# Routing and shared expert of the first expert layer in one stage

**Trace summary.** How to read it: one execution, slowest core, us unless ns; L and a number is a source line. 1 busy time by engine, 2 the same in 40 slices (tenths; PEclk the granted TensorE clock), 3 DMA queues, 4 the chain that set the end, 5 groups by cost and what they waited for, 6 DMA issues and landing times. The chain is left out here.

```text
span 1851.9 us, 38305 instructions
## 1 busy us (share of the span) xinstructions
PE 1357.4 (73%) x13394; PEld 1157.5 (63%) x13395; DVE 1063.2 (57%) x3369; ACT 645.8 (35%) x1598; POOL 592.8 (32%) x619
## 2 busy tenths in 40 slices
PE   0439687895579999197956356999964269999983
PEld 0439564774459999186745245777654159999982
DVE  8991444334723433382399934777535946666656
ACT  0001232211304444033767344666412034444430
POOL 5450000000616776214500021111102166777760
PEclk9999998898559999598988777999855589999995
DMA  1000001002017887751156685544103217878846
GB/s 50 1 1 2 18 1 35 23 18 95 1 39 233 256 261 216 157 152 37 50 227 259 256 267 178 164 150 154 37 4 144 91 60 249 256 258 258 240 139 228
DMA packets 126295, 243.72 MB, mean 132 GB/s; under 512 B 21888, under 2 KB 95128, under 8 KB 123858
## 3 DMA queue, kind: packets, MB, share of 16 engines
q1 hardware_dynamic: 110426, 211.54, 35.7%
q0 software_dynamic: 15360, 29.54, 4.4%
q10 hardware_dynamic: 376, 0.88, 0.1%
HBM read 184.22 MB, written 70.11 MB: 137 GB/s over the span
## 5 line engine op out<-in xcount | busy, mean ns | idle before, releaser
L1273 POOL DMA_INDIRECT ex_xg<-moe_rows,moe_idcols x160 | 171.9, 1075 | 90.9 <-ACT ex_y L1365 64.6
L1751 PE MATMUL bi_ps<-positions,bi_spread 64*32 64x128 f32 x4128 | 142.5, 294 | 63.0 <-ACT bi_spread L1761 47.7
L1279 POOL DMA_INDIRECT moe_picked<-ex_y,moe_tocols x160 | 162.5, 1016 | 61.4 <-issue 46.6
L1751 PEld LDWEIGHTS bi_ps<-positions,bi_spread 64*32 64x32 f32 x4128 | 122.0, 117 | 83.7 <-ACT bi_spread L1761 57.7
L1308 PE MATMUL ex_pg<-ex_xT,ex_w 128*128 128x128 f32 x1280 | 171.4, 278 | 0.0
L1308 PE MATMUL ex_pl<-ex_xT,ex_w 128*128 128x128 f32 x1280 | 170.8, 277 | 0.0
L1320 PE MATMUL ex_py<-moe_wd,ex_mid 128*128 x640 | 164.8, 380 | 1.2 <-DVE ex_mid L1412 0.7
L1308 PEld LDWEIGHTS ex_pg<-ex_xT,ex_w 128*128 128x128 f32 x1280 | 158.2, 194 | 0.1
L1308 PEld LDWEIGHTS ex_pl<-ex_xT,ex_w 128*128 128x128 f32 x1280 | 157.5, 194 | 0.0
L2180 ACT ACTIVATE a_pr<-a_sc,a_nm 128x257 f32<-128x257 f32 x256 | 115.5, 500 | 100.0 <-DVE a_nm L2136 99.8
L412 PE MATMUL s_ps<-s_x,s_q 64*64 64x32 f32 x1024 | 66.4, 311 | 105.0 <-DVEq L360 103.7
(11 more groups left out here) (362 smaller groups left out, 2778.1 us busy)
## 6 DMA issues: line engine op xcount, KB each, us to landing
ex_w<-in_m_w SPq DMA_DIRECT2D x160, 515.0 KB, 4.6
a_bt<-attn_bias SPq DMA_DIRECT2D x64, 516.0 KB, 5.9
attn_bias<-bi_T SPq DMA_DIRECT2D x14, 2322.0 KB, 8.2
out_yg<-moe_picked SPq DMA_DIRECT2D x32, 256.0 KB, 4.2
pj_yg<-moe_picked SPq DMA_DIRECT2D x24, 240.0 KB, 5.8
moe_wd<-in_m_down SPq DMA_DIRECT2D x1, 3840.0 KB, 11.7
ex_xg<-moe_rows,moe_idcols POOLq DMA_INDIRECT x160, 4.7
moe_picked<-ex_y,moe_tocols POOLq DMA_INDIRECT x160, 4.1
```

The source lines that it names most:

```text
L1273: nc.gpsimd.indirect_dma_start(xg[t % R][:], None, m.table, bass.IndirectOffsetOnAxis(idcols[:, t:t + 1], 0), bounds_check=m.NTOK - 1, oob ...
L1279: nc.gpsimd.indirect_dma_start(m.picked, bass.IndirectOffsetOnAxis(tocols[:, t:t + 1], 0), y[t % RY][:], None, bounds_check=m.K * m.NTOK - ...
L1751: last = nc.tensor.matmul(ps[s % 4][g * MB:(g + 1) * MB, i // 3, (i % 3) * NBK:(i % 3 + 1) * NBK], spread[s % 2][rw, c, i], pos[rw, table, ...
```

**Timings so far.**

| what | value |
|---|---|
| median of 3 runs | 1849.57 us |
| the profiled execution, its own time | 1853.7 us |
| its span in the profile | 1851.9 us |
| PE busy over the span | 1357.4 us (73%) |
| DVE busy over the span | 1063.2 us (57%) |
| ACT, POOL busy over the span | 645.8 us (35%), 592.8 us (32%) |
| PE busy and granted clock, 350 to 430 us (input stage) | 80.00 of 80 us, clock 1.00 |
| PE, DVE, POOL busy and granted clock, 450 to 500 us (routing) | 15.51, 46.85, 21.65 of 50 us, clock 0.50 |
| PE, DVE, POOL busy and granted clock, 500 to 547 us (routing) | 44.26, 9.64, 10.37 of 47 us, clock 0.50 |

**Computes.**

```python
h = h + _L0_ffn_ref(_layernorm(h, axis=-1), ...)

def _L0_ffn_ref(x, gate_w, fc1_w, fc1_b, geglu_mult, fc2_w, fc2_b, s_fc1_w, s_fc1_b, s_geglu_mult, s_fc2_w, s_fc2_b):
    xt = x.reshape(-1, d)
    logits = xt @ gate_w.T
    scores = jax.nn.softmax(logits, axis=-1)
    topk_w, topk_idx = jax.lax.top_k(scores, TOPK)                         # E = 15, TOPK = 3
    topk_w = topk_w / (jnp.sum(topk_w, axis=-1, keepdims=True) + 1e-20)
    comb = jnp.zeros((T, E), xt.dtype).at[jnp.arange(T)[:, None], topk_idx].add(topk_w)
    ...
    y = jnp.einsum("etd,te->td", yexp, comb)                              # the 15 routed experts
    hs = xt @ s_fc1_w.T + s_fc1_b                                          # the shared expert, FS = 512
    xs, gs = (hs[..., :FS], hs[..., FS:])
    as_ = jax.nn.gelu(gs, approximate=False) * xs * s_geglu_mult
    ys = as_ @ s_fc2_w.T + s_fc2_b
    return (y + ys).reshape(s, b, d)
```

**Patch.**

`moe0_input_phase` and the routing of the first layer become one stage, `shared_routing_phase`. All images are normalised, transposed and sent through the gate first; then TensorE runs the shared expert while DVE does the routing. ACT evicts both halves of the first product, and the second product too; GpSimd multiplies the halves and adds the result to `h`. The first products of the next image are issued before the second product of this one. TensorE's one-hot products come in after images 3, 4 and 5; four buffers of them lie in the memory of the normalised rows `xn`. The bias product comes last. All loops are unrolled. The second layer keeps its own routing function, without one subtraction that it did not use. Tile declarations and the DVE operations that are as before are cut to `...`; the functions that the lines with a minus stand for are printed above.

```diff
--- before.py
+++ after.py
@@ -713,133 +713,353 @@
-def moe0_input_phase(nc, h, ident, m, lg):
...
+def shared_routing_phase(nc, h, ident, m, comb, te, idcols, tocols, wcols, wd):
     FC = FS // P
+    E, K, M, C = m.E, m.K, m.M, m.C
+    PAIR = 2 * K * ETILE
+    SPLIT = TS // 16 * 16
+    with Phase(nc, "mr") as ph:
         sb, sem = ph.sb, ph.sem
+        xn, xT = sb("xn", [TS, NT, D]), sb("xT", [P, KC, B, SP])
         gw = sb("gw", [P, KC, E])
         w1, w2 = sb("w1", [P, KC, 2 * FS]), sb("w2", [P, FC, D])
         cols = sb("cols", [P, 3, FC])
+        gl, mid = [sb(f"gl{q}", [P, FC, SP]) for q in range(2)], [sb(f"mid{q}", [P, FC, SP]) for q in range(2)]
+        ys = [sb(f"ys{q}", [TS, IT, D]) for q in range(2)]
         norm = Norm(ph)
...
+        pa, px = ph.ps("pa", 2), ph.ps("px", 2)
+        plog, prank = ph.ps("plog"), ph.ps("prank")
+        py = [ph.ps(f"py{q}") for q in range(2)]
+        pid, pc = plog[:, 0, 0:2 * M], prank[0:TS, 0, BANK - E:BANK]
...
         block = ph.block()
+        GT, GB, HOTS = NT // 4, NT // 2, NT * D // (2 * PAIR)
+        xn_flat = xn[:].rearrange("p t d -> p (t d)")
+
+        def hot_p(g):
+            o = g % HOTS * 2 * PAIR
+            return xn_flat[:, o:o + PAIR].rearrange("p (t k e) -> p t k e", t=2, k=K)
+
+        def hot_t(g):
+            o = g % HOTS * 2 * PAIR + PAIR
+            return xn_flat[:, o:o + PAIR].rearrange("p (t k z m) -> p t k z m", t=2, k=K, z=2)
...
         @block.sync
         def _(sp):
+            sp.dma_start(gw[:], m.A["gate"]).then_inc(g_in, 16)
+            for dst, name in ((w1, "s_w1"), (w2, "s_w2"), (cols, "s_cols")):
                 sp.dma_start(dst[:], m.A[name]).then_inc(w_in, 16)
+            for dst, name in ((desc, "desc"), (real, "real"), (padslot, "padslot"), (iot, "tile_no"), (tri, "tri"),
+                              (count, "count"), (tok, "tok")):
+                sp.dma_start(dst[:], m.A[name]).then_inc(c_in, 16)
+            for b in range(B):
+                sp.wait_ge(xn_ready, b + 1)
+                for rows in (slice(0, SPLIT), slice(SPLIT, TS)):
+                    sp.dma_start(m.rows[b * IT:(b + 1) * IT].rearrange("t p d -> p t d")[rows],
+                                 xn[rows, b * IT:(b + 1) * IT]).then_inc(rows_out, 16)
+            sp.dma_start(b2[:], m.A["b2"]).then_inc(b2_in, 16)
+            sp.dma_start(wd[:], m.A["down"]).then_inc(wd_in, 16)
+            sp.wait_ge(zeroed, 1)
+            for k in range(K):
+                sp.dma_start(m.by_pick[k].rearrange("(b s) d -> b s d", b=B)[:, S], zero[:]).then_inc(cleared, 16)
+            sp.wait_ge(cleared, 16 * K)
+            sp.wait_ge(wd_in, 16)
+            sp.wait_ge(rows_out, 16 * 2 * B)
 
+        @block.gpsimd
+        def _(pool):
+            G = nc.gpsimd
+            G.memset(ones[:], 1.0).then_inc(ones_set, 1)
+            G.memset(zero[:], 0.0).then_inc(zeroed, 1)
+            pool.wait_ge(w_in, 16 * 3)
+            for f in range(FC):
+                G.tensor_scalar(w2[:, f, :], w2[:, f, :], cols[:, 2, f:f + 1], 1.0, ALU.mult, ALU.mult).then_inc(w2_ready, 1)
+
+            def middle(b):
+                for f in range(FC):
+                    pool.wait_ge(l_ready, b * FC + f + 1)
+                    pool.wait_ge(g_ready, b * FC + f + 1)
+                    G.tensor_tensor(mid[b % 2][:, f], mid[b % 2][:, f], gl[b % 2][:, f], ALU.mult).then_inc(mid_ready, 1)
+
+            middle(0)
+            for b in range(B):
+                if b + 1 < B:
+                    middle(b + 1)
+                for u in range(IT):
+                    pool.wait_ge(ys_ready, b * IT + u + 1)
+                    G.tensor_tensor(h[:, b * IT + u, :], h[:, b * IT + u, :], ys[b % 2][:, u], ALU.add).then_inc(y_done, 1)
+            pool.wait_ge(y_done, B * IT)
 
         @block.vector
         def _(dve):
             V = nc.vector
             own = Own(dve, own_v)
             norm.statistics(nc, dve, own, h)
+            for t in range(NT):
+                last = norm.scale_tile(nc, t, h, xn[:, t, :])
+                if t % IT == IT - 1:
+                    last.then_inc(xn_ready, 1)
+            dve.wait_ge(c_in, 16 * 7)
+            dve.wait_ge(lg_ps, B)
+            own(V.tensor_copy(lg[:], plog[0:TS, 0, 0:NT * E].rearrange("p (t e) -> p t e", t=NT)))
...
+            V.tensor_tensor(ex[:], top[:], top[:, :, 0:1].to_broadcast([TS, NT, K]), ALU.subtract)
+            V.tensor_tensor(work[:], lg[:], per_expert(top[:, :, 0]), ALU.subtract).then_inc(lg_shift, 1)
+            own(V.tensor_tensor(mask[:], oh[:, 0], oh[:, 1], ALU.add))
...
+            dve.sem_inc(mask_ready, 1)
+
+            dve.wait_ge(rank_ps, 1)
+            cnt, tiles, ones_row, end, base = (e5[:, n] for n in range(5))
+            own(V.tensor_scalar(cnt, pc, float(ETILE - 1), 1.0 / ETILE, ALU.add, ALU.mult))
...
+            own(V.tensor_tensor(rank[:], prank[0:TS, 0, 0:NT * E].rearrange("p (t e) -> p t e", t=NT),
+                                base.unsqueeze(1).to_broadcast([TS, NT, E]), ALU.add))
+            for k in range(K):
+                own(V.tensor_tensor(tmp[:], rank[:], oh[:, k], ALU.mult))
+                own(V.tensor_reduce(slot[:, :, k], tmp[:], AX.X, ALU.add))
...
+            dve.wait_ge(ex_ready, 1)
+            own(V.tensor_reduce(ssum[:, 0], work[:], AX.X, ALU.add))
...
+            own(V.tensor_tensor(wts[:], ex[:], ssum[:, 1].unsqueeze(2).to_broadcast([TS, NT, K]), ALU.mult))
+
+            V.memset(comb[:, :, E:C], 1.0)
+            own(V.tensor_tensor(comb[:, :, 0:E], oh[:, 0], per_expert(wts[:, :, 0]), ALU.mult))
+            for k in range(1, K):
+                own(V.tensor_tensor(tmp[:], oh[:, k], per_expert(wts[:, :, k]), ALU.mult))
+                own(V.tensor_tensor(comb[:, :, 0:E], comb[:, :, 0:E], tmp[:], ALU.add))
+            dve.sem_inc(comb_ready, 1)
+
+            dve.wait_ge(rows_out, 16 * 2 * B)
+            dve.wait_ge(xt_ps, B)
+            for g in range(GB):
+                t = 2 * g
+                free(dve, pair_ps, g - HOTS + 1)
+                own(V.tensor_tensor(hot_t(g)[:, :, :, 0], count[:, 0:M].unsqueeze(1).unsqueeze(1).to_broadcast([TS, 2, K, M]),
+                                    tile_f[:, t:t + 2].unsqueeze(3).to_broadcast([TS, 2, K, M]), ALU.is_equal))
+                V.tensor_tensor(hot_p(g), count[:].unsqueeze(1).unsqueeze(1).to_broadcast([TS, 2, K, ETILE]),
+                                part_f[:, t:t + 2].unsqueeze(3).to_broadcast([TS, 2, K, ETILE]), ALU.is_equal)
+                own(V.tensor_tensor(hot_t(g)[:, :, :, 1], hot_t(g)[:, :, :, 0],
+                                    wts[:, t:t + 2].unsqueeze(3).to_broadcast([TS, 2, K, M]), ALU.mult))
+                V.tensor_tensor(hot_t(g)[:, :, :, 0], hot_t(g)[:, :, :, 0],
+                                tok[:, t:t + 2].unsqueeze(3).to_broadcast([TS, 2, K, M]), ALU.mult).then_inc(hot_ready, 1)
+
+            dve.wait_ge(pair_ps, GB)
+            V.tensor_copy(wcols[:], pid[:, M:2 * M])
...
             dve.wait_ge(y_done, B * IT)
+            for g in range(GB):
+                dve.wait_ge(b_ps, g + 1)
+                V.tensor_tensor(h[:, 2 * g:2 * g + 2, :], py[g % 2][0:TS, 0, 0:2 * D].rearrange("p (t d) -> p t d", t=2),
+                                h[:, 2 * g:2 * g + 2, :], ALU.add).then_inc(b_done, 1)
+            dve.wait_ge(b_done, GB)
 
         @block.scalar
         def _(act):
+            A_ = nc.scalar.activation
+            norm.root(nc, act)
+            for b in range(B):
                 act.wait_ge(xt_ps, b + 1)
+                A_(xT[:, :, b], pa[:, :, 0:SP], ACT.Copy).then_inc(xt_ready, 1)
+            act.wait_ge(w_in, 16 * 3)
+
+            def gates(b):
+                free(act, y_ps, (b - 1) * IT)
                 for f in range(FC):
+                    n = b * FC + f
+                    act.wait_ge(g_ps, n + 1)
+                    A_(gl[b % 2][:, f], pa[:, n % 2, 0:SP], ACT.Gelu, bias=cols[:, 1, f:f + 1]).then_inc(g_ready, 1)
+                    act.wait_ge(x_ps, n + 1)
+                    A_(mid[b % 2][:, f], px[:, n % 2, 0:SP], ACT.Identity, bias=cols[:, 0, f:f + 1]).then_inc(l_ready, 1)
+
+            gates(0)
+            for b in range(B):
+                if b + 1 < B:
+                    gates(b + 1)
+                free(act, y_done, (b - 1) * IT)
+                for u in range(IT):
+                    n = b * IT + u
+                    act.wait_ge(y_ps, n + 1)
+                    A_(ys[b % 2][:, u], py[n % 2][0:TS, 0, 0:D], ACT.Copy).then_inc(ys_ready, 1)
+                if b == 0:
+                    act.wait_ge(lg_shift, 1)
+                    A_(work[:], work[:], ACT.Exp)
+                    A_(ex[:], ex[:], ACT.Exp).then_inc(ex_ready, 1)
+            for g in range(GT):
+                act.wait_ge(ct_ps, g + 1)
+                A_(combT[:, g * 4 * TS:(g + 1) * 4 * TS], px[0:C, g % 2, 0:4 * TS], ACT.Copy).then_inc(ct_ready, 1)
 
         @block.tensor
         def _(pe):
```

(172 more changed lines are left out.)

123 lines of the change are left out of this document (47 added, 76 removed).

**After the run.** New time over old: 0.9729, so faster.

The changed kernel takes 1798.66 us, the median of 4 runs (1795.7 to 1804.9), where the kernel before took 1849.09 us (1848.44 to 1851.83). The ratio is 0.9729, with the 95% interval 0.9699 to 0.9758: 50.4 us faster. The profiled execution took 1804.9 us with a span of 1803.1 us.

A forecast was written before the change was run, and what follows sets the result against it. TensorE was to pace the merged stage, DVE's routing hidden beside it: 11 + about 108 + 15.6 + 10.4 + 12 us gave 157 us, 71.5 us less than before, so 1778 us, range 1768 to 1800 us.

The forecast's parts named there:

- statistics, to the first transpose: Start of the new stage: 11 us of statistics up to the first transpose.
- eight images with transposes and gate products: New stage: about 108 us, the old 8 x 13.6 us, slow start kept, small waits between first products gone.
- one-hot products: TensorE's routing work in the new stage: 144 products at half of 22.10 / 102, 15.6 us.
- bias products: TensorE's bias products in the new stage: half of the old 20.77 us, 10.4 us.
- ranks, transposes of the weights, last add: Remainder of the new stage, with the exponential's table loads: 12 us together, as an estimate.
- in a stream that should hold full clock: New stage: only the routing's TensorE work stays on the path, at full clock instead of the old routing's granted 0.50.
- GpSimd stayed hidden: Shared expert: four products and three adds per image, near 0.79 us each, 5.6 us of a 12 us period.
- DVE's lists were ready: List work needs about 80 us beside 110 us of TensorE; one-hot groups ready when images 3 to 5 are through.
- The feared case: Unrolled stage never leaves half clock, its 134 us of products double: near 1912 us; slower kernel given 0.03.

**Why the prediction was right in its direction and 20 us too low.**

**The main cause.** The kernel got 50.4 us faster (1849.09 to 1798.66 us, ratio 0.9729, interval 0.9699 to 0.9758) because the routing of the first expert layer no longer has a stretch of the program to itself. With only that overlap undone, DVE's routing started after the shared expert and everything else left as changed, the kernel took 1854.31 us, ratio 1.002 to the kernel before. Two parts make up most of the 52.2 us by which its stage was longer than the changed one: DVE's picks and lists, some 35 us for which TensorE stood still (16.84 and 17.91 us), and the one-hot products, 31.09 us at half clock against 16.1 us inside the stream of wide products.

**The sum.** The prediction gave the new stage 157 us and took it off the 228.7 us of the two old ones (that is 71.7 us; it has 71.5 us); the stage takes 173.0 us. The kernel's 1798.66 us lie 20.7 us above the 1778 us forecast and 1.3 us under the upper end of the range, 1800 us; two of its four runs lie above that end. That it fell inside is partly luck, since the last term below was set 7 us too high and hid that much of the error. By terms:

| term | predicted us | measured us |
|---|---|---|
| statistics, to the first transpose | 11 | 11.0 |
| eight images with transposes and gate products | 108 | 21.7 + 99.7 = 121.4 |
| one-hot products | 15.6 | 16.1 |
| bias products | 10.4 | 19.7 |
| ranks, transposes of the weights, last add | 12 | 4.8 |

The 99.7 us are the window of the images (352.66 to 469.78 us) less 16.1 us of one-hot products and 1.3 us of ranks.

**The step that failed** is that the routing's TensorE work runs "in a stream that should hold full clock". For the one-hot products it held. It did not for the two ends of the stage. In front, transposes and products with the 15 gate columns follow each other for 21.7 us with 20.89 us recorded as busy, at a granted clock of 0.50, which is 1.2 GHz; the clock rose to 2.4 GHz only after the first wide products of the shared expert, near 357 us. Before the change the same products stood between wide ones and ran at full clock: six transpose instructions took 0.61 us there and 1.10 us here, twelve gate products 1.02 us there and 1.85 us here. At the end the clock fell within 3 us after the bias products had begun, and they took 19.65 us instead of 10.4 us. The Trainium skill, in "TensorE: Matmul & The Clock Gate" (What's actually happening), says that the clock is throttled by default and that activity releases it; here the first stretch never had it released and the second lost it, though TensorE is recorded as busy through both. Why these products alone did not hold the clock is open; the runs show that they did not, and that the transposes and gate products ran at full clock between wide ones.

**How much each end costs.** The front's share is shown: with eight steps of wide products put between the transposes, and with the points where TensorE needs DVE's picks and lists moved one image later, the stage took 164.3 us instead of 173.0 us and the kernel 1793.75 us. Without the later points the same front saved 8.4 us, and TensorE lost 8.69 us waiting for DVE's picks. The end's share was not won back in either of two ways. With the bias products between the wide products of the last image they took 12.4 us together, at clocks of 0.88 to 1.00, but the wide products behind them slowed from 1.03 to 1.9 us and the stage took 172.0 us. With half of them folded into the second layer, on top of that new front, they cost 0.73 us each at full clock and the stage took 164.9 us against 164.3 us; its front came to full clock later in that execution, which cost 3.2 us, so a gain of some 2.4 us by the folding is possible and not shown. So of the 9.3 us between 10.4 and 19.7 us some 7 us go with the half clock (19.7 against 12.4 us), and whether any order gives them back is open.

**Small terms.** The front and the images were also mis-sized without the clock. In the old stage the first transpose began at 328.71 us and the last second product ended at 442.43 us; these 113.7 us hold the slow start, and the new wide products save only some 0.2 us per image, so about 112 us were due and not 108 us. The last term was set too high by 7 us, since the ranks took 1.3 us and the exponential's table loads fell into TensorE's busy time.

**What was right.** GpSimd stayed hidden: its products took 0.86 us and its adds 0.78 us, 46 us of the images' 117 us, with 0.79 us predicted for each. DVE's lists were ready when TensorE came to them; in the images' window TensorE waited for no engine until the transposes of the weights. The feared case, the unrolled stage at half clock throughout, did not come; about 42 of its 173 us had TensorE busy near half clock.

**What to carry to other kernels.**

A serial chain on DVE can cost nothing once it runs beside a stage that TensorE fills, as here. Products put between wide ones can gain twice, in place and in clock: the one-hot products did; the 16-row bias products gained the clock, but the wide products behind them lost it. Do not price small products at full clock because the record shows TensorE busy: take the granted clock of a stretch that holds the same kind of products and nothing else. When the front of a pipeline gets faster, move the points at which it meets the slower engine, or the gain turns into a wait, and the wait can cost the clock again.

**What the runs showed of the hardware.**

TensorE's clock fell, or did not rise, while its records show no gap: 10.00 of 10 us busy from 340 to 350 us at 0.50 in the changed kernel, with transposes and 15-column products only, and 3.00 of 3 us busy from 475 to 478 us at 0.50, with 16-row bias products only, after 0.74 over the 2.5 us before. Between wide products, in the kernel before, the same transposes and 15-column products ran at 1.00. With the bias products in groups of six between the wide products of the last image, the groups ran at 0.88 to 1.00, and the wide products behind the second and the third group at 0.53 and 0.59.

DVE slowed beside GpSimd, which the prediction had not counted. The product of the one-hot rows with the weights (86 x 384, both inputs in SBUF) is taken from the view of one line, first in the changed kernel and then in the kernel with the overlap undone, where GpSimd is idle (count, then minimum, median and maximum ns, first and last start):

```profile
L913 DVE TENSOR_TENSOR mr_xn<-mr_xn,mr_wts x12: 548/1080/1085, 394.3 to 441.2; 86x384 f32<-86x384 f32 x12
```

```profile
L914 DVE TENSOR_TENSOR mr_xn<-mr_xn,mr_wts x12: 545/548/549, 486.0 to 513.7; 86x384 f32<-86x384 f32 x12
```

The median is 1080 ns beside GpSimd and 548 ns alone. GpSimd pays too: its 128 x 258 product takes from 730 to 1457 ns in the changed kernel, and 727 to 735 ns with the overlap undone, where DVE is idle beside it:

```profile
L813 POOL TENSOR_TENSOR mr_mid<-mr_mid,mr_gl x32: 727/731/735, 355.4 to 439.9; 128x258 f32<-128x258 f32 x32
```

The Trainium skill, in "SBUF — State Buffer" (Who interferes with whom), says that a DVE instruction with two SBUF inputs contends with a GpSimd instruction that reads SBUF; for these two the trace agrees. It does not for every DVE line of the list work: the 86 x 768 compare, also with two SBUF inputs, took 953 to 956 ns in the changed kernel and 953 to 955 ns alone. TensorE had no wait from any of it here.
